# Six-layer local attention, second stage: gelu moved to the head of the fourth step, three orders of work changed, inner loop written out

## The edit

Four things. (1) In step 3 of an odd sequence ScalarE loads the gelu table right behind the logarithm and exponential of the norms; the copy of the transposed weights (`pt`) and the square (`sq`) of that step run inside that table, then the gelu, then the table goes back; the step's softmax exponentials come in step 4, just ahead of step 4's own. For that step 4 VectorE takes the reciprocal at its end, and GpSimd scales last (`late`). (2) In every other step VectorE's reciprocal moves from the head of the step to behind the rotation products, and the scaled keys and query factors (`kr`, `rq`) move ahead of the masked scores. (3) GpSimd's wait for the reciprocal comes behind its sine product, in every step; its first scaling is a tensor_tensor. (4) `middle` is written out, without a loop. TensorE waits for `kr_ready` as well before it overwrites the norms.

```diff
             def middle(l):
-                sequence(l, 3, 1)
-                with eng.Fori(2, B // 2 - 1) as h:
-                    for par in range(2):
-                        sequence(l, 2 * h + par, par)
-                sequence(l, B - 2, 0)
+                for s in range(3, B - 1):
+                    sequence(l, s, s % 2)
...
# TensorE
                     pe.wait_ge(sq_ready, G + 1 + FIRST)
+                    pe.wait_ge(kr_ready, G + FIRST)
                     pe.wait_ge(rq_ready, G + FIRST)
...
# VectorE, step: order before: reciprocal, transpose, value, ..., qkc, qkx, masked, unit, vs, aot
-                if present(p, 3, k0, k1):
-                    dve.wait_ge(p_ready, G - 2 + FIRST)
...
-                    v.reciprocal(rec[:, (p - 3) % 2, :], psum[:, (p - 3) % 2, :]).then_inc(rec_ready, 1)
...
                     v.stream_shuffle(qkx[:, p % 2, :], qk[:, :], SWAP).then_inc(qkx_ready, 1)
...
+                late = odd and k2 and p == 4
+                if not late:
+                    sums(G, p, k0, k1)       # the reciprocal
+                    unit(G, p, k0, k1)       # kr, rq
+                masked(G, p, k0, k1)         # masked scores and their minimum
+                if late:
+                    unit(G, p, k0, k1)
...
                     v.tensor_copy(aot[:, odd if p >= 4 else 1 - odd, c, :], OO[:, 0:T]).then_inc(aot_ready, 1)
+                if late:
+                    sums(G, p, k0, k1)
...
# ScalarE
+                turn = odd and k2 and p == 3
+                if turn:
+                    nc.scalar.preload_act_table_set("gelu_and_others")
                 if present(p, 4, k0, k1):
...
                     a(sq[:, :], QK[:, :], ACT.Square).then_inc(sq_ready, 1)
...
+                if turn:
+                    act.wait_ge(fgate_ready, (n - 1) * FC + FIRST)
+                    a(fgate[:, :, :, :], fgate[:, :, :, :], ACT.Gelu).then_inc(fact_ready, 2)
+                    nc.scalar.preload_act_table_set("natural_log_exp_and_others")
+                else:
+                    if odd and k2 and p == 4:
+                        exponentials(G - 1, 3, k0, k1)
+                    exponentials(G, p, k0, k1)
...
-                if odd and k2 and p == 3:
-                    nc.scalar.preload_act_table_set("gelu_and_others")
-                    act.wait_ge(fgate_ready, (n - 1) * FC + FIRST)
-                    a(fgate[:, :, :, :], fgate[:, :, :, :], ACT.Gelu).then_inc(fact_ready, 2)
-                    nc.scalar.preload_act_table_set("natural_log_exp_and_others")
...
# GpSimd
-                if present(p, 3, k0, k1):
-                    pool.wait_ge(rec_ready, G - 2 + FIRST)
                 if k0:
                     pool.wait_ge(qkx_ready, G + 1 + FIRST)
                     g.tensor_tensor(qks[:, p % 2, :], qkx[:, p % 2, :], sinw[:, :], ALU.mult).then_inc(qks_ready, 1)
...
+                late = odd and k2 and p == 4
+                if not late:
+                    scaled(G, p, k0, k1)     # waits for rec_ready, then scales the weights
...
                     g.tensor_tensor(qkr[:, par, :], qkc[:, par, :], qks[:, par, :], ALU.add).then_inc(qkr_ready, 1)
+                if late:
+                    scaled(G, p, k0, k1)
```

More of the change, by code:

```diff
@@ L821, in step @@
                     dve.wait_ge(tables_ready, l + 1 + FIRST)
-                if present(p, 3, k0, k1):
-                    dve.wait_ge(p_ready, G - 2 + FIRST)
-                    if present(p, 5, k0, k1):
-                        dve.wait_ge(sc_ready, G - 4 + FIRST)
-                    v.reciprocal(rec[:, (p - 3) % 2, :], psum[:, (p - 3) % 2, :]).then_inc(rec_ready, 1)
                 if present(p, 4, k0, k1):
@@ L915, in step, with sums, unit, masked @@
                     v.tensor_copy(aot[:, odd if p >= 4 else 1 - odd, c, :], OO[:, 0:T]).then_inc(aot_ready, 1)
+                if late:
+                    sums(G, p, k0, k1)
+            def sums(G, p, k0, k1):
+                if present(p, 3, k0, k1):
+                    dve.wait_ge(p_ready, G - 2 + FIRST)
+                    if present(p, 5, k0, k1):
+                        dve.wait_ge(sc_ready, G - 4 + FIRST)
+                    v.reciprocal(rec[:, (p - 3) % 2, :], psum[:, (p - 3) % 2, :]).then_inc(rec_ready, 1)
+            def unit(G, p, k0, k1):
+                if present(p, 1, k0, k1):
+                    par = (p - 1) % 2
+                    dve.wait_ge(rn_ready, G + FIRST)
+                    dve.wait_ge(qkr_ready, G + FIRST)
+                    if present(p, 3, k0, k1):
+                        dve.wait_ge(s_done, G - 2 + FIRST)
+                        dve.wait_ge(max_ready, G - 2 + FIRST)
+                    v.scalar_tensor_tensor(kr[:, par, :], NV[:, 0:T], NORM_MAX, qkr[:, par, T:2 * T],
+                                           ALU.min, ALU.mult).then_inc(kr_ready, 1)
+                    v.tensor_scalar(rq[:, par, :], NV[:, T:T + 4], NORM_MAX, -1.0, ALU.min, ALU.mult).then_inc(rq_ready, 1)
+            def masked(G, p, k0, k1):
+                if present(p, 2, k0, k1):
+                    par = p % 2
+                    dve.wait_ge(consts_in, 16)
+                    dve.wait_ge(s_done, G - 1 + FIRST)
+                    dve.wait_ge(rq_ready, G - 1 + FIRST)
+                    if present(p, 4, k0, k1):
+                        dve.wait_ge(t_done, G - 3 + FIRST)
+                        dve.wait_ge(ptp_ready, G - 3 + FIRST)
+                    for i in range(HPC):
+                        for t, (lo, hi) in enumerate(((0, P), (P, SPAN))):
+                            k = HPC * t + i
+                            last = v.tensor_tensor_reduce(pp[:, par, i, lo:hi], SS[:, i, lo:hi],
+                                                          cst[:, C_LOCAL + lo:C_LOCAL + hi], rq[:, par, k:k + 1], BIG,
+                                                          ALU.add, ALU.min, nb[:, par, k:k + 1])
+                    last.then_inc(max_ready, 1)
             def value(m, j, par, k3):
@@ L1094, in step, with exponentials @@
                     act.wait_ge(b1_ready, l + 1 + FIRST)
-                if odd and k2 and p == 3:
-                    nc.scalar.preload_act_table_set("gelu_and_others")
-                    act.wait_ge(fgate_ready, (n - 1) * FC + FIRST)
-                    a(fgate[:, :, :, :], fgate[:, :, :, :], ACT.Gelu).then_inc(fact_ready, 2)
-                    nc.scalar.preload_act_table_set("natural_log_exp_and_others")
+            def exponentials(G, p, k0, k1):
+                if present(p, 2, k0, k1):
+                    par = p % 2
+                    act.wait_ge(max_ready, G - 1 + FIRST)
+                    if present(p, 4, k0, k1):
+                        act.wait_ge(rec_ready, G - 3 + FIRST)
+                    for i in range(HPC):
+                        for t, (lo, hi) in enumerate(((0, P), (P, SPAN))):
+                            k = HPC * t + i
+                            last = a(pp[:, par, i, lo:hi], pp[:, par, i, lo:hi], ACT.Exp, bias=nb[:, par, k:k + 1],
+                                     scale=-1.0, accum_out=psum[:, par, k:k + 1])
+                    last.then_inc(p_ready, 1)
             def gate(m, j, par, k3):
@@ L1145, in shift, with scaled @@
                 pool.wait_ge(xr_ready, 2 * m + 2 + FIRST)
+            def scaled(G, p, k0, k1):
+                if present(p, 3, k0, k1):
+                    par = (p - 3) % 2
+                    pool.wait_ge(rec_ready, G - 2 + FIRST)
+                    g.tensor_tensor(pp[:, par, 0, 0:P], pp[:, par, 0, 0:P], rec[:, par, 0:1].to_broadcast([P, P]),
+                                    ALU.mult)
+                    for k in range(1, HPC * TQ):
+                        i, t = k % HPC, k // HPC
+                        lo, hi = (0, P) if t == 0 else (P, SPAN)
+                        last = g.tensor_scalar(pp[:, par, i, lo:hi], pp[:, par, i, lo:hi], rec[:, par, k:k + 1], 1.0,
+                                               ALU.mult, ALU.mult)
+                    last.then_inc(sc_ready, 1)
             def step(l, n, at, p, k0, k1, k2, k3, role, odd):
```

## The program it belongs to

```python
for i in range(6):                      # DEPTH
    x = attn_layer(shift_tokens(x), Wqkv[i], q_scale[i], k_scale[i], Wo[i]) + x
    x = ffn_layer(shift_tokens(x), ln_g[i], ln_b[i], W1[i], b1[i], W2[i], b2[i]) + x

def attn_layer(x, Wqkv, qs, ksc, Wo):   # 16 heads of 64
    q, k, v = split_heads(x @ Wqkv)
    q = rotary(l2norm(q) * qs, scale); k = rotary(l2norm(k) * ksc, 1 / scale)
    # windows of 32: a query sees its own window and the one before, causal
    attn = softmax(where(mask, -max, q k^T * 8.0), -1)
    return concat_heads(attn @ v) @ Wo

def ffn_layer(x, g, bln, W1, b1, W2, b2):
    a, gate = split((layernorm(x) * g + bln) @ W1 + b1)
    return a * gelu(gate) @ W2 + b2     # exact gelu, inner width 341
```

## The kernel as it stood

| what | value |
|---|---|
| time, median of 3 runs | 4972.85 us (4953.17 to 4980.8) |
| profiled execution: time / span | 4966.66 us / 4964.8 us |
| granted TensorE clock, mean | 0.961 |
| TensorE matmul busy | 4579.2 us, 92% of the span |
| VectorE busy | 3755.5 us, 76% |
| GpSimd busy | 3698.2 us, 74% |
| ScalarE busy | 3462.2 us, 70% |
| gelu, one instruction (48 of them) | 1.48 us |
| chain that ended last | PE 32%, DVE 25%, issue 15%, ACT 13%, POOL 12% |

### Profiler output for the unedited kernel

One profiled execution on the slowest core, in us unless ns is written; L12 is line 12 of the kernel. 1 busy time (PEld: TensorE's weight loads), 2 busy tenths in 40 slices (PEclk: granted clock), 3 DMA queues, 4 the chain that ended last, 5 costly groups with the idle time before them and its releaser, 6 DMA issues.

```text
span 4964.8 us, 122156 instructions
## 1 busy us (share of the span) xinstructions
PE 4579.2 (92%) x33712; PEld 3591.1 (72%) x33712; DVE 3755.5 (76%) x14136; ACT 3462.2 (70%) x11475; POOL 3698.2 (74%) x5602
## 2 busy tenths in 40 slices
PE   8999799999899999999999999999999999999997
PEld 5666577777777777777777777777777777777775
DVE  5666587778778777777787777777777777877876
ACT  4555477777767777777777767777777777777775
POOL 4444588778878778777788877778877878877875
PEclk9999799999999999999999999999999999999999
DMA  1000000000000000000000000000000000000000
GB/s 68 0 0 0 14 2 1 1 1 1 9 17 1 1 1 1 9 17 1 1 1 1 9 16 1 1 1 1 23 2 1 1 1 2 11 2 1 1 1 18
DMA packets 8849, 29.97 MB, mean 6 GB/s; under 512 B 704, under 2 KB 5568, under 8 KB 7232
## 3 DMA queue, kind: packets, MB, share of 16 engines
q1 hardware_dynamic: 8256, 23.92, 1.3%
HBM read 21.82 MB, written 2.10 MB: 5 GB/s over the span
## 4 chain that ended last, share of the span: by engine, by line
PE 32%; DVE 25%; issue 15%; ACT 13%; POOL 12%; DVEq 2%; ACTq 0%; POOLq 0%; DMA 0%; SPq 0%
ACT pp L1064 8%; DVE pp L871 7%; DVE qkx L859 6%; DVE qkc L858 6%; POOL pp L1167 4%; PE TN L679 4%; POOL qks L1161 4%; PE QY L561 2%; POOL qkr L1177 2%; PE TN L681 2%; PE OO L525 2%; PE TN L508 2%; PE TN L587 2%; PE QY L563 2%; PE QY L562 2%
## 5 line engine op out<-in xcount | busy, mean ns | idle before, releaser
L1161 POOL TENSOR_TENSOR qks<-qkx,sinw 128x512 f32<-128x512 f32 x768 | 980.0, 1276 | 885.9 <-DVE qkx L859 869.7
L1064 ACT ACTIVATE pp<-pp,nb 128x128 f32<-128x128 f32 (+1 forms) x3072 | 1235.9, 404 | 312.6 <-DVE nb L871 312.6
L1167 POOL TENSOR_SCALAR pp<-pp,rec 128x128 f32<-128x128 f32 (+1 forms) x3072 | 1127.0, 386 | 4.1 <-DVE rec L827 4.1
L871 DVE CUSTOM_DVE_ANT_0 pp<-SS,cst,rq 128x128 f32<-128x128 f32 (+1 forms) x3072 | 946.2, 364 | 127.3 <-PE TN L587 56.9
L1050 ACT ACTIVATE pt<-TN 128x512 f32<-128x512 f32 x768 | 458.7, 597 | 753.6 <-PE TN L587 753.2
L1177 POOL TENSOR_TENSOR qkr<-qkc,qks 128x512 f32<-128x512 f32 x768 | 983.8, 1281 | 0.2
L679 PE MATMUL TN<-sq,cst 128*128 128x256 f32 x1536 | 526.3, 425 | 132.7 <-DVE rq L884 125.7
L858 DVE TENSOR_TENSOR qkc<-QY,cosw 128x512 f32<-128x512 f32 x768 | 527.8, 687 | 146.1 <-PE QY L563 137.3
L1064 ACT ACTIVATION_READ_ACCUMULATOR pp<-pp,nb 128x1 f32 x3072 | 574.6, 187 | 0.0
L859 DVE STREAM_SHUFFLE qkx<-QY 128x512 f32<-128x512 f32 x768 | 563.4, 734 | 0.0
L646 PE MATMUL OO<-pt,vs 128*64 128x160 f32 x3072 | 390.0, 333 | 170.3 <-ACT pt L1050 165.4
(11 more groups left out here) (153 smaller groups left out, 10865.2 us busy)
## 6 DMA issues: line engine op xcount, KB each, us to landing
wa<-in_attn_w SPq DMA_DIRECT2D x6, 1538.0 KB, 6.8
wf<-in_ffn_w SPq DMA_DIRECT2D x6, 512.0 KB, 3.5
wf<-in_ffn_w SPq DMA_DIRECT2D x6, 388.0 KB, 4.1
stream<-in_x SPq DMA_DIRECT2D x4, 512.0 KB, 12.1
out_y<-skip SPq DMA_DIRECT2D x4, 512.0 KB, 3.6
toep<-in_toeplitz SPq DMA_DIRECT2D x1, 1536.0 KB, 10.5
cst<-in_consts SPq DMA_DIRECT2D x1, 1296.5 KB, 7.2
wf<-in_ffn_w SPq DMA_DIRECT2D x6, 192.5 KB, 2.4
```

Of the source, the lines that this page charges most:

```text
L871: last = v.tensor_tensor_reduce(pp[:, par, i, lo:hi], SS[:, i, lo:hi], cst[:, C_LOCAL + lo:C_LOCAL + hi], rq[:, par, k:k + 1], BIG, ALU.ad ...
L1064: last = a(pp[:, par, i, lo:hi], pp[:, par, i, lo:hi], ACT.Exp, bias=nb[:, par, k:k + 1], scale=-1.0, accum_out=psum[:, par, k:k + 1])
L1161: g.tensor_tensor(qks[:, p % 2, :], qkx[:, p % 2, :], sinw[:, :], ALU.mult).then_inc(qks_ready, 1)
L1167: last = g.tensor_scalar(pp[:, par, i, lo:hi], pp[:, par, i, lo:hi], rec[:, par, k:k + 1], 1.0, ALU.mult, ALU.mult)
```

## Expected

The prediction took a ring of VectorE and ScalarE to set an ordinary step's length, with no engine full. From 4973 us it subtracted 120 (ring), 145 (gelu) and 15 (loop) for about 4690 us, between 4560 and 4840.

## Measured

Change in run time: -4.0%.

The changed kernel takes 4766.15 us (median of 4 runs, 4761.8 to 4772.79) against 4968.84 us before (median of 4, 4953.17 to 4980.8): a ratio of 0.9602, 95% interval 0.9579 to 0.9625, or 203 us less. The time lies inside the range; the point, 4690 us, was 76 us too low.

What follows compares the result with a forecast made beforehand.

Steps and rivals of the forecast that it cites:

- The gelu: Two steps around each of 48 gelus, 4.6 us over two ordinary ones (219 us); 1.5 us a gelu stays, 145 us gained.
- The sum: 4973 us less 120, 145 and 15 us for three gains, giving about 4690 us for the whole kernel.
- The opened ring: Ordinary steps: reciprocal moved behind the rotation products ends VectorE's 393 us wait for ScalarE's exponentials; a third, about 120 us, gained.
- TensorE's own work as the limit of steps 0 to 3: Steps 0 to 3 after the reciprocal's move: TensorE's own work then binds; no separate size given.
- The way to a slower kernel that the prediction named: Masked scores about 0.7 us later every step; ScalarE's slack used up costs 0.2 to 0.3 us in 768 steps: about 5020 us.
- The loop: Loop's end holds ScalarE up 28 times, 45 us; step across it 0.5 us longer; writing out 30 rounds gives 15 us.

## Looking back

### Why the prediction was right in its range and its point too low

The main cause of the 203 us is the gelu's new place. With the orders of before and the loop written out, moving the gelu with what goes with it (the postponed exponentials, the late reciprocal and scaling) took the kernel from 4935.41 to 4786.72 us, 149 us. With everything changed but the gelu put back at its old place the kernel took 4967.75 us, as slow as before. In steps, from the kernel before: writing out the loop 26 us (4961.67 to 4935.41), the gelu 149 us, the new orders on top 21 us (4786.72 to 4766.15); 196 us, and the 7 us that are left to 203 are the spread of the medians of the kernel before (4961.67 to 4968.84).

- **The gelu: forecast 145 us, measured 149 us. The step was right, its close size partly luck.** The prediction took the two steps around one gelu, 4.6 us longer than ordinary ones, and let 1.5 us of that stay. With the old orders and the loop written out, an odd sequence took 4.00 us more than an even one with the gelu at its old place and 0.95 us at its new one: 3.05 us gained, 48 times 146 us. Both numbers of the prediction were about 0.6 us too large, and the two misses cancelled. With the new orders 1.85 us stay, and there the same move is worth 202 us (4967.75 to 4766.15), since the old place costs more with them.

- **One half of why a gelu cost so much was not in the prediction: TensorE's clock.** At the old place ScalarE was taken for 4.1 us by two table loads and the gelu just when TensorE was about to need its copy of the weights. TensorE had 1.33 us of work in 4 us, and in the 6 us behind that its granted clock was 0.51, the lower level; the norm matmuls took 1.22 us there for two against 0.70 us at the full clock. So the second long step (7.06 us against 5.28) was not the stall itself but the slow matmuls behind it. The kernel before shows this by itself: of the 30 gelus in sequences 5 to 13 of its layers the clock fell behind 26, where that step took 6.80 us on average, and stayed behind 4, where it took 4.53 us, while the step ahead took 8.07 us in both. Without the fall the two steps are 2.04 us longer than two ordinary ones, so about half of the 4.00 us was the clock; by an estimate from these numbers the stall accounts for some 50 of the 149 us (48 times 2.04 - 0.95) and the clock for the rest. At the new place TensorE had 5.74 of 6 us and 4.74 of 5 us of work and the clock stayed at 1.00. The sum did not need this, since it took both long steps from the trace.

- **The table loads stand in the sum as the trace has them**, 1.28 us each, and the gelu began 1.30 us after the first load did. The Trainium skill, page "ScalarE: Activation LUTs", section "What ACT_TABLE_LOAD costs", gives about 1283 ns for the load, and the trace agrees. The Trainium skill adds there a drain of about 1380 ns a switch. This trace shows none, with 0.02 us at most between a load and the instructions of ScalarE on either side of it.

- **The opened ring: forecast 120 us, measured 21 us. This is the term that failed.** The prediction said that VectorE's reciprocal, waiting 393 us for ScalarE's exponentials, closes a ring of two engines that sets the length of every step, and that without it a third of that wait is gained. The wait did go, to 26 us. But the reciprocal was not the only link between the two engines. In steps 0 to 2 ScalarE copies the feed-forward gate behind its exponentials, and VectorE begins the step after with a value that needs the copy: the same ring, through another operation, with the keys now standing in it ahead of the masked scores. VectorE's wait for that copy grew from 8 to 178 us, and the steps that begin with a value went from 5.2 to 5.3 us up to 5.45 us. With the copy moved ahead of the exponentials in two of its three steps the kernel took 4717.03 us, 49 us less, and those two steps were back at 5.28 and 5.27 us. They came back to their length of before and no lower. So in these steps the wait for the exponentials hid another limit, and counting a third of it there was the mistake. The prediction had named TensorE's own work as the limit of steps 0 to 3 once the ring was open. That fits (VectorE, at the head of the step behind them, then waits 0.83 us for TensorE's projection), but no run shortened TensorE's work to show it, and the chain that ended last in that kernel ran more through GpSimd (37%) than through TensorE (22%). In the changed kernel itself it was not TensorE that set these steps.

- **In steps 4 to 7 of an even sequence the rest was lost less clearly.** Steps 4, 6 and 7 fell by 0.3 to 0.6 us, to 4.58, 4.87 and 4.73 us. Step 5 rose from 5.76 to 5.91 us. That GpSimd's amount of work, 18.6 of 20.1 us there, sets these steps was disproved: with its 1.8 us product taken out of them the time was 4768.69 us and step 5 still 5.91 us. In that trace VectorE waits for ScalarE's square of the centred values, which also stands behind the exponentials; that this closes the ring in step 5 is read from the trace and was not tried by moving it. A rival is left open for steps 4, 6 and 7. With the reciprocal later, GpSimd scales later, and VectorE's longest new wait, 570 us in 746 waits against 17 us before, is the one at the transposition until GpSimd has scaled. At the end of step 7 it is 1.15 us. GpSimd's share of the chain that ended last rose from 12% to 27%. So there the new orders may have put a ring of VectorE and GpSimd (products, sine product, scaling, sum) in the place of the old one; no run tried it.

- **The way to a slower kernel that the prediction named shows beside the gelu, and is small.** It was that scores and exponentials, coming later in every step, use up ScalarE's slack ahead of the copy. With the new orders an odd sequence takes 1.85 us more than an even one, with the old ones 0.95 us, so 0.9 us 48 times, 43 us, are given back there. The step ahead of the gelu's copy grew most (6.66 against 5.58 us), as it would if later exponentials delay the table load; that this is the cause is argued, not tried. And with the gelu at its old place the new orders cost 32 us in all (4935.41 to 4967.75); in the trace of that kernel VectorE stands 3.75 us at keys that wait for the norms, with the masked scores behind them.

- **The loop: forecast 15 us, measured 26 us.** The prediction counted 0.5 us a round, from the one step across the edge. The step on the other side of the edge was longer too: with the loop, 5.66 us at the end of an odd sequence and 5.49 us at the start of the next, against 5.24 us for both with the loop alone written out. That makes 0.67 us at each of 36 edges, entry and exit among them, or 24 us. Writing the loop out was worth 26 us in the kernel before and 26 us in the changed one.

### What to carry to other kernels

Moving a long operation is worth what its neighbours wait for, not its own duration: two table loads and a gelu of 4.1 us cost about 1 us (0.95 with the old orders, 1.85 with the new) where they fill time in which ScalarE waits anyhow, and 4 us with a slow TensorE behind them where they stand ahead of what the others need. When a wait closes a ring of two in-order engines, look for every other operation that takes the same way round before counting on its removal: here the copy of the gate, which ScalarE made behind its exponentials and VectorE needed at the head of a step, closed it again, and moving the copy in two steps gave 49 us. A wait of VectorE for ScalarE that goes away is worth only what the next limit of that step leaves: 393 us of it brought 21 us. And measure parts in both combinations: the new orders were 32 us slower with the gelu at its old place and 21 us faster with it at the new one.

### What the runs showed of the hardware that was not expected

A stall of TensorE mostly cost a second time here. Behind a stretch with 1.33 us of matmuls in 4 us the granted clock was 0.51 over the next 6 us, and so it went behind 40 of 48 such stalls; behind the other 8, one of them with the same 1.33 us of work, it stayed at 1.00, and the next step was about 2.3 us shorter. What decides between the two no run shows. The mean over the span went from 0.961 to 0.984 when the stalls around the 48 gelus went. With the gelu at its old place and the new orders the stalls were longer, the clock fell behind 47 of 48, and the mean was 0.949.

A round of a loop with two written-out sequences in it cost 0.87 us over straight-line code, measured twice in kernels that are 170 us apart.
